# Where the blank slot rows and cleared sum tables of layer 2 are written

## The chip, the core and the metric

The kernel runs on one core of a Trainium2 chip. The metric is device time in microseconds, the median of several executions. The core has a matrix engine (PE in the profile, its weight loads PEld), a vector engine (DVE), a scalar engine (ACT), a general engine (POOL, GpSimd) and a queue engine for transfers (SP). All transfers run on the core's 16 DMA engines. SP and ACT hand over plain transfers, each with a queue of its own (q1 and q10 in the profile); POOL hands over indirect ones (q0).

## The reference, cut to what matters

Two layers, each attention over a context (B = 8 rows, T = 512 tokens, D = 256, 16 heads, context of 1024 keys) and then a mixture of experts. Layer 1 has 8 experts, each token goes to 2. Layer 2 has 64 experts, each token goes to 8, and an expert takes at most 128 tokens:

```python
x = x + attention0(layernorm(x), ctx)            # layer 1
x = x + experts0(layernorm(x))                   # 8 experts, top 2
x = x + attention1(layernorm(x), ctx)            # layer 2
x = x + experts1(layernorm(x))                   # 64 experts, top 8

# experts1, the routed part
slot = jnp.minimum(pos, CAPACITY)                # CAPACITY = 128
buf = jnp.zeros((E, CAPACITY + 1, H), x.dtype).at[e_flat, slot].set(x[tok])
gu_e = jnp.einsum('ech,ehf->ecf', buf, expert_gate_up_w)
act = _silu(gu_e[..., :I]) * gu_e[..., I:]
out_e = jnp.einsum('eci,eih->ech', act, expert_down_w)
y = out_e[e_flat, slot] * w_flat[:, None]        # dropped tokens give 0
y = y.reshape(T, TOP_K, H).sum(axis=1)
```

A slot that no token fills must hold zeros (or something that adds nothing), and the sums over a token's experts must begin from zero.

## The kernel before, in words

Each engine has its own written program, and the engines meet at semaphores. The order of work is written out by hand. It has four stages: the attention rows of layer 1 (`rows(0)`), the experts of layer 1, the attention rows of layer 2 (`rows(1)`), the experts of layer 2.

**Attention rows.** `rows(l)` runs phases r = -2 to 8. In one phase up to four rows of the batch are in work at once: row r+1 has its maxima found, row r (`row_b`) has its exponentials and weighted values computed, row r+2 gets its keys and queries, row r-1 (`row_c`) gets its output product, its layer norm, its router and its slots. `scores` of each engine loops over the chunks of 256 keys that the masks leave; inside it goes over the 16 heads h, and small pieces of the other rows' work are put between the heads. On ACT a head has two exponentials (L1248); at h = 5 follow `row_normalized` (L1201) and `front_kept` (L1178), at h = 6 `row_kept` (L1207). At the end of a phase ACT hands over the row's maxima (L1214), and `between` stores the finished row (L1287). SP loads keys (L478), stores and reloads queries (L495, L499), stores keys (L561) and values (L567).

**Slots.** POOL scatters each normalized token, with its weights and its number, into `slot_rows[l]`, one table row for each slot of an expert (L721). A row of layer 2's table is XW + 1 = 321 words: 256 of the token, 64 weights, the token's number.

**Experts of layer 1.** After `rows(0)`, POOL clears `zeros` (L759) and `blanks` (L760, L761) and then scatters 16 padding tiles (L765); the first two of them must land before SP may load the first tokens. Then a loop goes over the experts e = 0 to 7, and inside over that expert's groups of 256 tokens, called a unit here. A unit is: SP loads 256 slot rows (L631), PE transposes them (L1087, 4 instructions), gate and up products (L1097, 16), ACT takes the silu (L1296), DVE multiplies (L1749), PE does the down product (L1107, 8), DVE converts the indices (L1755) and weighs the result (L1757), and POOL adds the two halves to `row_table` with an accumulating indirect transfer each (L749). DVE may not overwrite `idx0[:, j]` before the same half's add of the unit before has landed:

```python
1753                dve.wait_ge(s["wcol0_ready"], u + 1)
1754                dve.wait_ge(added0[j], u * 16 + 16)
1755                dve.tensor_copy(idx0[:, j:j + 1], wcol0[:, 1, j, E0:E0 + 1]).then_inc(s["idx0_ready"], 1)
```

**Tables of layer 2.** ACT writes them beside these experts. Ahead of each expert's loop it hands over one store of 1284 KB into `slot_rows[1]` (L1316), whose source `blanks` holds 8 blank slot rows side by side in each of 128 partitions, and two stores of 512 KB of zeros into the two `side` tables (L1319), 2.3 MB for an expert and 18 MB in all. POOL waits for all of them before `rows(1)` (L780). Layer 2's experts load the slot rows and sum into `out` and the two `side` tables.

## Time and profile before

| | |
|---|---|
| time, median of 3 runs | 1809.91 us (1809.85 to 1815.03) |
| profiled execution: its time | 1813.24 us |
| profiled execution: span from first to last instruction | 1811.4 us, so 1.8 us lie around the span |
| PE busy | 1372.0 us (76%) |
| DVE, ACT, POOL busy | 876.7, 650.1, 725.1 us |
| attention rows of layer 1 | about 27 to 603 us |
| experts of layer 1 | about 615 to 886 us |
| attention rows of layer 2 | about 890 to 1610 us |
| experts of layer 2 | about 1610 to 1811 us |

The median is what is to be predicted. The rows further below come from the one profiled execution, so sums are made against 1813.24 us and then carried over to the median.

### The profile page before, as it was taken

The numbers are of one execution on the slowest core, as the hardware profiler recorded it, in microseconds if no ns is written. First come the engines' busy times: TensorE is split into PE (matmuls) and PEld (weight loads), VectorE is DVE, ScalarE is ACT, GpSimd is POOL, SyncE is SP. The second block draws the span as 40 slices with busy tenths as digits, with TensorE's granted clock in tenths as the row PEclk, the third lists the DMA queues.
The fourth block names the chain that finished last, engine by engine and source line by source line (L and its number), as shares of the span: only waits on it lengthen the run. The fifth ranks groups of instructions, "written<-read, shape, count | busy, mean of one in ns | idle before, by whom it ended". The sixth has DMA issues, their size and how long they took to land. (4 is left out here: it accounts for less than half of the span.)

```text
span 1811.4 us, 28832 instructions
## 1 busy us (share of the span) xinstructions
PE 1372.0 (76%) x7186; PEld 840.2 (46%) x7230; DVE 876.7 (48%) x2541; ACT 650.1 (36%) x1214; POOL 725.1 (40%) x643
## 2 busy tenths in 40 slices
PE   2679998899797288888556888989988887638850
PEld 1334455445343276677422445455454443336640
DVE  4556666665653132333235666666756642313320
ACT  1123544354344031112112564654745554113310
POOL 5110122122022553444321123745646456657671
PEclk9689999999999598999766999999999899869985
DMA  4444344634624376566545424646336232039978
GB/s 137 121 137 132 98 133 138 180 101 148 182 87 136 103 189 171 127 127 178 108 113 145 136 77 143 209 142 174 92 98 200 77 116 94 13 87 314 238 110 169
DMA packets 160662, 248.19 MB, mean 137 GB/s; under 512 B 25928, under 2 KB 127529, under 8 KB 156424
## 3 DMA queue, kind: packets, MB, share of 16 engines
q1 hardware_dynamic: 109090, 170.48, 31.7%
q0 software_dynamic: 38176, 47.72, 14.1%
q10 hardware_dynamic: 13254, 28.35, 4.3%
q8 instruction: 59, 0.97, 0.2%
q14 instruction: 83, 0.68, 0.1%
HBM read 148.14 MB, written 137.39 MB: 158 GB/s over the span
## 5 line engine op out<-in xcount | busy, mean ns | idle before, releaser
L1248 ACT ACTIVATE work<-yy 128x512 f32<-128x512 f32 x512 | 278.1, 595 | 460.0 <-PE yy L842 214.3
L1512 DVE TENSOR_REDUCE mxu<-sc 128x2 f32<-128x512 f32 x512 | 329.8, 687 | 211.9 <-PE sc L832 199.5
L721 POOL DMA_INDIRECT slot_rows<-xw_row,slots x320 | 315.3, 985 | 277.0 <-DVEq L1699 154.6
L832 PE MATMUL sc<-k_max,q_stack 96*128 96x256 bf16 (+1 forms) x1024 | 198.5, 293 | 39.7 <-DVE mxu L1512 27.0
L842 PE MATMUL yy<-q_stack,k_exp 102*128 102x512 bf16 x512 | 183.7, 399 | 8.5 <-ACT work L1248 4.1
L749 POOL DMA_INDIRECT row_table<-work,idx x72 | 111.2, 1544 | 138.2 <-DVE work L1757 115.6
L832 PEld LDWEIGHTS sc<-k_max,q_stack 96*128 96x128 bf16 (+1 forms) x1024 | 99.3, 103 | 143.4 <-DVE mxu L1512 53.2
L856 PE MATMUL mm<-work,v_now 128*32 128x512 f32 x1024 | 136.6, 617 | 0.7 <-ACT work L1248 0.4
L685 POOL TENSOR_TENSOR rstd_front<-var_front,half 128x4 f32<-128x4 f32 x16 | 21.4, 1340 | 287.8 <-DVE var_front L1432 287.8
L828 PE MATMUL sc<-fore,ident_b 128*128 x256 | 103.5, 404 | 31.2 <-DVE mxu L1512 27.9
L1097 PE MATMUL sc<-work,fore 128*128 128x256 f32 x432 | 102.0, 391 | 4.0 <-issue 3.3
L1097 PEld LDWEIGHTS sc<-work,fore 128*128 128x128 f32 x432 | 84.6, 197 | 18.5 <-issue 5.3
L842 PEld LDWEIGHTS yy<-q_stack,k_exp 102*128 102x128 bf16 x512 | 51.2, 100 | 66.9 <-ACT work L1248 31.8
L845 PE MATMUL yy<-mask,ident_b 128*128 x212 | 81.8, 386 | 0.0
L871 PE MATMUL mm<-fore,wk 128*128 128x256 f32 x128 | 41.8, 462 | 50.1 <-DMA fore<-in_ctxT 34.2
L733 POOL MEMSET ot<- 128x2048 f32 x16 | 28.9, 1806 | 122.5 <-PE sc L1079 122.5
L690 POOL TENSOR_TENSOR rstd<-var,half 128x4 f32<-128x4 f32 x16 | 16.3, 1019 | 145.2 <-DVE var L1432 145.2
L353 POOL DMA_INDIRECT side<-work,eid x42 | 64.8, 1544 | 22.7 <-DVE work L422 18.8
L903 PE MATMUL mm<-fore,wq 128*128 128x512 f32 x128 | 70.1, 674 | 4.0 <-ACT fore L1178 1.4
L1296 ACT ACTIVATE work<-sc 128x256 f32<-128x256 f32 x72 | 27.4, 384 | 122.8 <-PE sc L1097 122.8
L988 PE MATMUL sc<-xnT,mask 128*128 128x512 f32 x128 | 62.8, 613 | 9.3 <-DVE fore L1494 9.3
L1107 PE MATMUL yy<-fore,work 128*128 128x256 f32 x216 | 56.2, 406 | 16.4 <-DVE work L1749 16.2
(251 smaller groups left out, 2351.1 us busy)
## 6 DMA issues: line engine op xcount, KB each, us to landing
q_stack<-q_scratch SPq DMA_DIRECT2D x96, 256.0 KB
k_max<-k_scratch SPq DMA_DIRECT2D x102, 128.0 KB, 3.1
k_exp<-k_scratch SPq DMA_DIRECT2D x102, 128.0 KB, 2.8
q_scratch<-fore SPq DMA_DIRECT2D x96, 128.0 KB
q_stack<-in_w SPq DMA_DIRECT2D x30, 384.0 KB, 5.3
slot_rows<-work ACTq DMA_DIRECT2D x8, 1284.0 KB
work<-slot_rows SPq DMA_DIRECT2D x64, 160.5 KB, 3.8
work<-slot_rows SPq DMA_DIRECT2D x37, 265.0 KB
```

Source lines behind the costliest of these rows:

```text
L353: pool.indirect_dma_start(out=(out, *side)[e % NT], in_=eout[:, e % EO, :], in_offset=None, out_offset=bass.IndirectOffsetOnAxis(ap=eid[:, ...
L721: pool.indirect_dma_start(out=slot_rows[l], out_offset=bass.IndirectOffsetOnAxis(ap=slots[b % 2][:, t, k:k + 1].bitcast(U32), axis=0), in_ ...
L749: pool.indirect_dma_start(out=row_table[0], in_=out0[:, j, :], in_offset=None, out_offset=bass.IndirectOffsetOnAxis(ap=idx0[:, j:j + 1].bi ...
L828: pe.matmul(sc_a[v % 2], ident_b[:, :], mask_q[:, 2 * half_:2 * half_ + 2, ds(mask_keys, CH)], start=True, stop=False)
L832: last = pe.matmul(sc_a[v % 2][:, t, :], q_a[0:rows, h, columns], k_max[0:rows, h, :], start=bool(l), stop=bool(l) or t == 1)
L842: last = pe.matmul(sc_b[c], k_exp[0:ROW_END, h, c * P:(c + 1) * P], q_b[0:ROW_END, h, :], start=True, stop=bool(l))
L845: last = pe.matmul(sc_b[c], ident_b[:, :], mask0[:, ds(mask + c, 1), :].rearrange("p c t -> p (c t)"), start=False, stop=True)
L856: last = pe.matmul(m_pv[32 * j:32 * j + 32, :], v_now[:, k, 4 * g + j, :], probs[:, (4 * g + j) % RING, k, :], start=(k == 0), stop=(k == ...
L903: last = pe.matmul(kv, wq[l][:, k, m * P:(m + 1) * P], xnT_front[:, k, :], start=(k == 0), stop=(k == KD - 1))
L1097: last = pe.matmul(sc[:, half_, m * 512:m * 512 + 2 * P], gu0[e][:, k, f:f + P], xgT0[:, k, :], start=(k == 0), stop=(k == KD - 1))
L1248: act.activation(probs[:, h % RING, c, :], sc_b[c], ACT.Exp).then_inc(z["exp_done"], 1)
L1512: dve.tensor_reduce(mxu[:, 2 * (v % 2):2 * (v % 2) + 2, v // 2], sc_a[v % 2], AX.X, ALU.max).then_inc(z["a_read"], 1)
```

## The change

The 24 stores move out of the expert stage into the attention rows of layer 1. In each of the phases r = 0 to 7, ACT hands over three stores at h = 5, between `row_normalized` and `front_kept`. They need a source that is there from the beginning. So `blank` becomes the first 256 words of `blank_row`, one blank slot row of 321 words in each partition, which POOL writes in the prologue; a step of 0 in the source repeats it 8 times for the slot rows, and its first 256 words 4 times for the zeros. The sizes of the stores stay; the pieces they fall into do not: 128 x 8 pieces of 1284 bytes in place of 128 of 10272, and 128 x 4 of 1024 bytes in place of 128 of 4096. `blanks` goes, and `zeros` shrinks from 1024 words to the 256 that two small stores still need. Each set of stores waits for the set before it. SP waits for all of them before it loads the weights of the last three experts of layer 1, one of which lies over `blank_row`; POOL waits for the same count before `rows(1)` as before. One more preset transfer of one word is handed over in the prologue.

```diff
-        blank = work[:, 7680:7680 + D]
-        ones_f = work[:, 7936:7936 + P]
+        blank = work[:, 7424:7424 + D]
+        blank_row = work[:, 7424:7424 + XW + 1]
+        bo_row = work[0:1, 7748:7748 + D]
+        ones_f = work[:, 8064:8064 + P]
...
-        blanks = work[:, 3840:3840 + BLANKS * (XW + 1)].rearrange("p (e n) -> p e n", e=BLANKS)
-        zeros = ot[:, 0:2, :].rearrange("p g t -> p (g t)")
+        zeros = ot[:, 0, 0:CH]
...
                     wait_apart(sp, z["o_ps"], in_all(sp, ahead, n * B) * 2)
+                    wait_apart(sp, s["blank_filled"], sp.snap(n * (NT * B * 16) + 16))
                     for e in range(W0_FORE + 1, E0):
                         expert_weights(sp, l, e)
...
-            pool.memset(blank, 0.0).then_inc(s["tables_made"], 1)
+            pool.memset(blank_row[:, 0:XW], 0.0).then_inc(s["tables_made"], 1)
+            pool.iota(blank_row[:, XW:XW + 1].bitcast(I32), pattern=[[0, 1]], base=NTOK, channel_multiplier=1
+                      ).then_inc(s["blanks_made"], 1)
+            pool.wait_ge(s["blanks_made"], 1)
...
             pool.memset(zeros, 0.0).then_inc(s["blanks_made"], 1)
-            pool.memset(blanks[:, :, 0:XW], 0.0).then_inc(s["blanks_made"], 1)
-            pool.iota(blanks[:, :, XW].bitcast(I32), pattern=[[0, BLANKS]], base=NTOK, channel_multiplier=1
-                      ).then_inc(s["blanks_made"], 1)
...
-            pool.wait_ge(s["blank_filled"], NT * B * 16 + 32)
+            wait_apart(pool, s["blank_filled"], pool.snap(chunks(pool, 0)[0] * (NT * B * 16) + 48))
...
+                def tables_of_layer_2(b, own):
+
+                    wait_apart(act, s["blank_filled"], act.snap(own * (NT * 16) + 16) if not isinstance(own, int) else own * (NT * 16) + 16)
+                    act.dma_start(slot_rows[1].rearrange("(p e) n -> p e n", e=E1)[:, b * BLANKS:(b + 1) * BLANKS, :],
+                                  blank_row.unsqueeze(1).to_broadcast((P, BLANKS, XW + 1))).then_inc(s["blank_filled"], 16)
+                    for table in side:
+                        act.dma_start(table[b * T:(b + 1) * T, :].rearrange("(p t) n -> p t n", p=P),
+                                      blank.unsqueeze(1).to_broadcast((P, TT, D))).then_inc(s["blank_filled"], 16)
...
+                        if row_b is not None and not l and h == 5:
+                            tables_of_layer_2(row_b, in_layer(act, n, r, i))
...
             for e in range(E0):
                 n, before = steps_of_expert(act, e)
-                act.dma_start(slot_rows[1].rearrange("(p e) n -> p e n", e=E1)[:, e * BLANKS:(e + 1) * BLANKS, :], blanks
-                              ).then_inc(s["blank_filled"], 16)
-                for table in side:
-                    act.dma_start(table[e * T:(e + 1) * T, :].rearrange("(p t) n -> p (t n)", p=P), zeros
-                                  ).then_inc(s["blank_filled"], 16)
                 with act.Fori(0, n) as i:
```

How instructions stand on the engines, at three places.

ACT in a phase of layer 1's rows, before, from the normalized row of h = 5 on (`xw_row` is the normalized row, `fore` the front row, `yy` the scores, `work` the exponentials; L318 is a step of a wait):

```order
L1201 ACTIVATE xw_row<-x_row,nmr,rstd 128x256 x4
L1177 REGISTER_ALU
L1178 ACTIVATE fore<-mm 128x512
L318 REGISTER_ALU
L1247 REGISTER_ALU
L1248 ACTIVATE work<-yy 128x512
```

The same place now:

```order
L1202 ACTIVATE xw_row<-x_row,nmr,rstd 128x256 x4
L318 ISA
L1232 DMA slot_rows<-work 128x8x321
L1235 DMA side<-work 512x1x256 x2
L1178 REGISTER_ALU
L1179 ACTIVATE fore<-mm 128x512
```

Three stores and a wait stand between the normalized row and everything ACT does next, the exponentials of h = 6 included.

ACT at the first expert of layer 1, before (`steps` is the table of how many units each expert has):

```order
L1312 DMA key_scratch<-ot 3x256
L330 TENSOR_LOAD steps
L330 ISA x2
L331 TENSOR_LOAD steps
L331 ISA x2
L1316 DMA slot_rows<-work 128x2568
L1319 DMA side<-ot 128x1024 x2
L1321 UNCONDITIONAL_BRANCH
L1321 ISA
L1296 ACT_TABLE_LOAD
L1296 ACTIVATE work<-sc 128x256
```

The same place now:

```order
L1325 DMA key_scratch<-ot 3x256
L330 TENSOR_LOAD steps
L330 ISA x2
L331 TENSOR_LOAD steps
L331 ISA x2
L1329 UNCONDITIONAL_BRANCH
L1329 ISA
L1308 ACT_TABLE_LOAD
L1308 ACTIVATE work<-sc 128x256
```

The three stores are gone from here, and from the same place ahead of each of the other seven experts.

POOL between the last token scatter of layer 1 and the expert loop, before and now (`ot` holds `zeros`, `work` held `blanks`):

```order
L721 DMA slot_rows<-xw_row,slots 34816x265 x8
L759 MEMSET ot 128x1024
L760 MEMSET work 128x8x320
L761 IOTA work 128x8
L765 DMA slot_rows<-work 34816x265 x16
```

```order
L725 DMA slot_rows<-xw_row,slots 34816x265 x8
L763 MEMSET ot 128x256
L766 DMA slot_rows<-work 34816x265 x16
L330 TENSOR_LOAD steps
L330 ISA x2
```

Two of the three fills ahead of the padding scatters are gone and the third is a quarter of its size.

## Rows read from the trace of the kernel before

**Rows 1.** Busy time by stretch: us, each engine (instructions), PE clock, DMA share, GB/s.

```profile
354.00:407.00 53.00, 49.16 (x286) 26.69 (x294) 35.05 (x109) 27.95 (x54) 13.41 (x14) 0.98 0.40 123
...
626.00:883.00 257.00, 221.87 (x1010) 186.21 (x1010) 79.91 (x285) 55.84 (x114) 117.82 (x80) 0.94 0.64 154
```

**Rows 2.** Waits from 612 to 885 us: waiter, releaser, us in total, times, longest.

```profile
DVE idx L1755 <- DMA row_table<-work,idx: 95.3, 55, 8.1
```

**Rows 3.** The adds of L749: us from issue to landing.

```profile
DMA to landing us min/median/max: 3.6/3.9/10.5
```

**Rows 4.** Timeline, PE, the last undisturbed unit: start us, us, engine, line, operation.

```profile
875.68 0.60 PE L1087 MATMUL mm<-consts,work 128*128 128x128 f32 x4
...
881.30 0.60 PE L1087 MATMUL mm<-consts,work 128*128 128x128 f32 x4
```

**Rows 5.** Timeline at the beginning of an expert, 782 to 802 us.

```profile
782.82 1.54 POOL L749 DMA_INDIRECT row_table<-work,idx  x1 [1.69 <-DVE work L1757]
...
783.81 0.34 ACTq L1316 DMA_DIRECT2D slot_rows<-work  x1
...
788.81 0.60 PE L1087 MATMUL mm<-consts,work 128*128 128x128 f32 x4
...
791.59 0.15 DVE L1755 CAST idx<-wcol 128x1 int32<-128x1 f32 x1 [6.53 <-DMA row_table<-work,idx]
...
794.37 3.78 PE L1107 MATMUL yy<-fore,work 128*128 128x256 f32 x8 [4.96 <-DVE work L1749]
...
801.90 0.60 PE L1087 MATMUL mm<-consts,work 128*128 128x128 f32 x4
```

**Rows 6.** Timeline, PE: first, second and last of seven unit starts without a long stall.

```profile
818.75 0.60 PE L1087 MATMUL mm<-consts,work 128*128 128x128 f32 x4
...
825.25 0.60 PE L1087 MATMUL mm<-consts,work 128*128 128x128 f32 x4
...
857.39 0.60 PE L1087 MATMUL mm<-consts,work 128*128 128x128 f32 x4
```

**Rows 7.** Timeline, the beginning of the expert stage, 615 to 643 us.

```profile
615.03 0.95 POOL L759 MEMSET ot<- 128x1024 f32 x1 [1.68 <-issue]
...
618.42 1.00 POOL L765 DMA_INDIRECT slot_rows<-work  x1 [0.16 <-issue]
...
625.75 1.12 PE L1087 MATMUL mm<-consts,work 128*128 128x128 f32 x4 [25.99 <-DMA work<-slot_rows]
...
632.13 0.37 ACTq L1316 DMA_DIRECT2D slot_rows<-work  x1
...
634.45 1.28 ACT L1296 ACT_TABLE_LOAD   x1 [6.94 <-issue]
...
642.67 0.66 PE L1087 MATMUL mm<-consts,work 128*128 128x128 f32 x4 [0.48 <-DMA work<-slot_rows]
```

**Rows 8.** Timeline of a row phase at h = 6 and 7, 377 to 381 us.

```profile
377.52 1.10 ACT L1207 ACTIVATE xnT<-sc 128x512 f32<-128x512 f32 x2
...
379.33 1.84 PE L945 MATMUL mm<-gate,xnT 128*128 128x8 f32 x16
```

**Rows 9.** ACT's issues of the two zero stores: ns min/median/max, all 16.

```profile
L1319 ACTq DMA_DIRECT2D side<-ot x16: 450/886/1233, 632.5 to 853.6; - x16
```

**Rows 10.** SP's waits in one row phase, 354 to 410 us.

```profile
SPq L319 <- DVE fore L1473: 9.6, 1, 9.6
```

**Rows 11.** Timeline, SP: the first store of queries in the same phase.

```profile
395.65 1.88 SPq L495 DMA_DIRECT2D q_scratch<-fore  x3
```

**Rows 12.** Busy time by stretch, columns as in rows 1.

```profile
377.00:389.00 12.00, 11.94 (x76) 6.52 (x76) 5.66 (x19) 5.70 (x13) 4.10 (x5) 1.00 0.69 213
389.00:400.00 11.00, 9.11 (x58) 3.85 (x57) 10.41 (x36) 4.50 (x9) 0.00 (x0) 1.00 0.11 36
664.00:672.00 8.00, 7.44 (x37) 6.35 (x36) 1.79 (x7) 2.02 (x5) 1.94 (x2) 1.00 0.94 310
```

**Rows 13.** Issues by line, one a chunk and row, both layers.

```profile
v_scratch<-v_out SPq DMA_DIRECT2D x16, 512.0 KB
```

More of the change, by code:

```diff
@@ L194, in build @@
         tok_id = [[v[:, :, D + E0] for v in xw], [v[:, :, XW].bitcast(I32) for v in xw]]
-        bo_row = work[0:1, 7424:7424 + D]
-        blank = work[:, 7680:7680 + D]
-        ones_f = work[:, 7936:7936 + P]
+        blank = work[:, 7424:7424 + D]
+        blank_row = work[:, 7424:7424 + XW + 1]
+        bo_row = work[0:1, 7748:7748 + D]
+        ones_f = work[:, 8064:8064 + P]
         probs = work[:, 0:RING * KT * T].rearrange("p (s k t) -> p s k t", s=RING, k=KT)
@@ L454, in _ @@
                     load(table[NTOK + d * P:NTOK + (d + 1) * P, :], blank, s["table_filled"])
-            presets = (at[0]["k_spilled"], at[1]["k_spilled"], *(common[name] for name in ("v_spilled", "q_spilled", "max_rows")))
+            presets = (at[0]["k_spilled"], at[1]["k_spilled"], *(common[name] for name in ("v_spilled", "q_spilled", "max_rows")), s["blank_filled"])
             sp.wait_ge(s["consts_in"], 16)
@@ L1302, in rows @@
                     between(l, r, n, ahead)
+            act.wait_ge(s["blanks_made"], 1)
             rows(0)
@@ L1306, in _ @@
             kept0(0)
-            act.wait_ge(s["blanks_made"], 3)
+            act.wait_ge(s["blanks_made"], 2)
             past_rows = nc.s_assert_within(act.snap(chunks(act, 1)[0] * B), 0, B * NCH,
```

## The prediction

> **What bounds the kernel now.** I read the busy times by stretch first, then the waits inside the expert stage of layer 1, then its timeline, and last the timeline of one row phase, since the change takes work from the one and gives it to the other. Both stages are held by PE: it is busy 221.87 of 257 us in the experts of layer 1 and 49.16 of 53 us in a row phase [rows 1]. A stage held by PE loses time only where PE is made to wait, so the question for both places is which wait reaches PE.
>
> In the expert stage one chain comes close to PE. The weighing of a unit waits on DVE for the add of the same half one unit earlier: 95.3 us in 55 waits [rows 2]. An add lands 3.6 to 10.5 us after its issue, 3.9 in the median [rows 3]. An undisturbed unit takes 5.62 us from one transpose to the next [rows 4]. At the start of an expert it looks otherwise [rows 5]: an add is issued at 782.82, the three stores of the tables from 783.81 on, and DVE gets the index buffer back only at 791.59, 8.8 us after the issue. DVE is then late with the product, PE stands for 4.96 us, and the matmuls behind it run at the lower clock (1.2 GHz): the down product takes 3.78 us. That unit takes 801.90 - 788.81 = 13.09 us, and it is one of four of this kind. While such a set of stores is under way the 16 DMA engines are 0.94 busy at 310 GB/s for 8 us [rows 12]. So the stores reach PE, through the adds.
>
> **Term 1, the expert stage without the stores.** From the first transpose at 625.75 [rows 7] to the last at 881.30 [rows 4] are 255.6 us for 36 units.
> - The first two units take 642.67 - 625.75 = 16.9 us. ACT's three issues begin at 632.13, and the table load that the first silu needs follows at 634.45 [rows 7]; without them it moves up by 2.3 us, and PE waits for this silu. That makes 14.6 us. The lower clock there comes from the pause before the stage, which stays.
> - The other 34 units: at best 5.62 us each plus 0.9 us at each of the 7 beginnings of an expert, where DVE and POOL read their step counts: 825.25 - 818.75 = 6.50 against 5.62 [rows 4, 6]. That is 191.1 + 6.3 = 197.4 us. At worst they go as the best longer stretch with stores in it goes now, six units from 818.75 to 857.39 in 38.6 us, 6.44 each [rows 6], an expert's start included: 219.0 us. I take 6.2 us a unit, 210.8 us, nearer to the upper end, because the 5.62 is seen only in short stretches after a unit at the lower clock, in which the adds can catch up, while the adds' own loop is as long: landing 3.9 [rows 3], the conversion and weighing some 0.6, and the way back to POOL behind the other half's 1.54 us issue.
> - Stage: 14.6 + 210.8 = 225.4 us, a gain of 30.2 us; ends 212.0 and 233.6 us, gains of 43.6 and 22.0.
>
> **Term 2, the start of that stage.** POOL's fills begin at 615.03, the first padding scatter at 618.42 [rows 7]: 3.4 us. What stays is a fill of 256 words, about 0.5 us with its wait, worked out from 0.95 us for 1024 words with room for a fixed part. PE waits 26 us for the load behind these scatters, so all of it counts: 2.9 us gained, at least 0 if something beside it ends as late.
>
> **Term 3, the row phases.** Here the change adds. The masks leave one chunk for a row: the values are stored 16 times for 8 rows in 2 layers [rows 13]. So each set is written once, 8 sets in all; the bytes do not grow.
> ACT stands still while it hands over. One store into the slot rows takes 0.34 us at 783.81 [rows 5], the two zero stores 0.45 to 1.23 us each, 0.89 in the median [rows 9]: 0.34 + 2 x 0.89 = 2.1 us, less a little for medians of a skewed pair; I take 2.0 us a phase. Queued behind it on ACT are the second front transpose's copy, the exponentials of h = 6 and `row_kept`; for these PE waits. ACT is full at this point: the last piece of `row_kept` ends at 377.52 + 1.10 = 378.62, and PE's router product starts at 379.33 [rows 8]. The cover is 0.7 us. So PE loses 1.3 us a phase, and since PE holds the phase, the end moves by as much: 8 x 1.3 = 10.4 us. Lower end 0: ACT's sequencer may hand over while the four instructions of the normalized row still run. Upper end: three issues of 1.23 us, 3.7 us, less 0.7, times 8 = 24 us.
> The transfers themselves I cost at nothing, and this is their cover: between the keys stored and reloaded and the queries stored, SP waits 9.6 us for DVE [rows 10], and the DMA engines are 0.69 busy from 377 to 389 us and 0.11 busy from 389 to 400 [rows 12]. A set is 0.94 x 8 = 7.5 us of all 16 engines, other traffic included; 0.31 x 12 = 3.7 us are free in the first stretch, the rest takes 4 us more, to about 393, and the queries are stored from 395.65 on [rows 11]. If the small pieces make a set twice as long, that cover is gone and the second half of it stands beside the queries' way out and back.
> The Trainium skill speaks against this term: its page "DMA: Bandwidth & Descriptors", section "Issuing engines are not separate DMA queues", says that transfers of all issuing engines run on the same 16 DMA engines and interleave. By that rule the set would hold up the row phase's transfers as it holds up the adds; the rows on SP's wait and the DMA shares say that nobody waits there.
>
> **The rest costs nothing.** SP's new wait stands ahead of the last weights, over 20 us after the last set; behind it are only these weights, for experts 5 to 7. POOL's fill and index column in the prologue and SP's sixth preset lie beside DVE's work on the chunk counts, for which all engines wait in the prologue. POOL's wait before the rows of layer 2 is met long before.
>
> **The sum.** -30.2 - 2.9 + 10.4 = -22.7 us. Against the profiled execution, 1813.24 us, that is 1790.5; against the median of the runs, 3.3 us lower, 1787.2. The ends of the terms together: -46.5 us (1763) and +2 us (1812).
>
> **Rivals.**
> 1. *The rows hide it and the units run clean.* Units at 5.62 us and a row cost of 0 to 3 us: -44 us, 1766. For it: ACT waits for PE right after h = 7, so it has time in the phase as a whole. Against it: ACT is full exactly there. The same section of the Trainium skill calls the time to hand over a transfer usually small beside the transfer itself; by this rule the term would be near this case. Chance 0.13.
> 2. *The adds' own loop makes the stalls.* If the long stalls at the beginning of an expert come from POOL draining its adds and reading step counts, and not from the stores, they stay. Then only 2.3 and 2.9 us are gained and 10.4 lost: +5.2 us, 1815, down to 1806 if the shorter excesses still shrink. For it: every one of the four long stalls is within two units of an expert's beginning, where both happen. Against it: the beginning in [rows 6] passes without one, and the landing of 8.8 us [rows 5] is no matter of POOL's. Chance 0.10.
> 3. *ACT is held by its own first store.* The last issue of a set takes up to 1.23 us where the one before takes 0.45 [rows 9], so it is already held by 0.78 us, with 256 pieces ahead of it. Now 1536 pieces are ahead. If the hold grows with the pieces, it is 4.7 us, ACT stands 2.0 - 0.8 + 4.7 = 5.9 us, PE loses 5.2 us a phase, 41.6 us in all: 1809.9 - 33.1 + 41.6 = 1818.4, slower than before. It decides from 4.8 us of standing a phase, where 8 x 4.1 us eat terms 1 and 2, 33.1 us. Against it: the bytes are the same. Chance 0.13.
>
> **How the numbers follow.** Forecast 0.64 (1772 to 1802), rivals 0.13, 0.10 and 0.13. A measurement can tell 0.3%, 5.4 us, from no change. Faster by more: forecast and rival 1, 0.77. Within: rival 2, 0.10. Slower by more: rival 3, 0.13. The range of 8 in 10 is 1767 to 1808: it takes in the forecast, half of rival 1 and the milder parts of the other two.
>
> **What would show it.** Right: the adds' longest landing falls from 10.5 us to near 5, no unit after the second takes over 8 us, the stage lasts about 225 us from first to last transpose, the first transpose comes about 3 us sooner after the last token scatter, and each row phase is 1 to 2 us longer with the extra wait of PE at the router product. Wrong: units that stay above 6.4 us without any store beside them (term 1), a row phase longer by over 3 us with ACT's third issue stretched (rival 3), or SP's 9.6 us gone and PE waiting for queries at the beginning of a phase (the transfers' cover).

## The result and the profile after

The changed kernel takes 1789.5 us in the median of 6 runs (1782.5 to 1796.8), the kernel before 1809.6 in the same comparison: a ratio of 0.989 with a 95% interval of 0.986 to 0.993. Two further comparisons of the same pair, shown below, gave 0.988 (0.985 to 0.991) and 0.988 (0.985 to 0.992), so the change gains 20 to 21.5 us. The forecast was 1787.2 us, a gain of 22.7.

The profiled execution of after has a span of 1790.3 us, 21.1 us below the profiled one of before. Three marks cut both spans into four pieces: ACT's last row store of the attention (line 1287 before, 1299 after), the first transpose of the expert stage and the last one.

| piece | before, us | after, us | difference | forecast |
|---|---|---|---|---|
| start to the last row store | 596.1 | 605.9 | +9.8 | +10.4 |
| row store to the first transpose | 29.7 | 27.0 | -2.7 | -2.9 |
| first to last transpose, 36 units | 255.6 | 227.4 | -28.2 | -30.2 |
| last transpose to the end | 930.1 | 930.1 | 0.0 | 0 |

This looks like a forecast that came true in every term. The first line is not what it seems. In most row phases PE never waits behind the three stores, and about 5 of the 9.8 us come about in a single phase; both are shown below.

The busy times by stretch of after, for a row phase and for the expert stage, answer to [rows 1]:

```profile
354.00:416.00 62.00, 55.86 (x342) 29.72 (x338) 41.45 (x124) 27.67 (x55) 15.20 (x15) 1.00 0.60 177
633.00:865.00 232.00, 214.03 (x1012) 180.06 (x1012) 78.69 (x289) 55.88 (x114) 119.07 (x81) 0.99 0.53 90
```

In the expert stage PE's busy time falls from 221.87 to 214.03 us, because the granted clock rises from 0.94 to 0.99: what goes is the standing and also the slow matmuls behind it. The DMA share falls from 0.64 to 0.53, and in a row phase it is now 0.60, against 0.44 to 0.49 in the four phases of 61 to 65 us behind the first row store of the kernel before. The waits of the expert stage and the landing of the adds answer to [rows 2, 3]. Waits, 626 to 905 us:

```profile
DVE idx L1763 <- DMA row_table<-work,idx: 90.9, 63, 2.6
...
PE yy L1108 <- DVE work L1757: 13.3, 22, 1.2
```

The adds of line 753, from issue to landing:

```profile
DMA to landing us min/median/max: 3.6/3.8/4.8
```

DVE's wait for the index buffer adds up to about as much as before (90.9 against 95.3 us), and that is no contradiction: the longest one is 2.6 us instead of 8.1, and it was behind the long ones that PE stood for up to 5.0 us; behind a wait of DVE's product it now stands for 1.2 us at most. The longest landing is 4.8 us instead of 10.5.

The adds were not the only way by which the stores reached PE. In the stage of the kernel before, 640 to 880 us, PE also waits four times for the load of a unit's slot rows:

```profile
PE yy L1107 <- DVE work L1749: 21.2, 14, 5.0
PE mm L1087 <- DMA work<-slot_rows: 6.4, 4, 4.0
```

In the same stretch of after the second line is gone. The prediction named the adds alone; they are the larger part.

The timeline of the stage's beginning and its last transpose answers to [rows 4, 7]:

```profile
624.74 0.31 POOL L763 MEMSET ot<- 128x256 f32 x1 [1.58 <-issue]
625.50 0.98 POOL L766 DMA_INDIRECT slot_rows<-work  x1 [0.45 <-issue]
...
632.87 1.12 PE L1088 MATMUL mm<-consts,work 128*128 128x128 f32 x4 [23.29 <-DMA work<-slot_rows]
...
639.27 1.28 ACT L1308 ACT_TABLE_LOAD   x1 [4.65 <-issue]
...
646.85 0.60 PE L1088 MATMUL mm<-consts,work 128*128 128x128 f32 x4
...
860.23 0.60 PE L1088 MATMUL mm<-consts,work 128*128 128x128 f32 x4
```

POOL's fill has shrunk to 0.31 us, and the first padding scatter follows 0.76 us after the fill begins instead of 3.39. The table load comes 6.40 us after the first transpose instead of 8.70, which is the 2.3 us of the three issues. The first two units take 646.85 - 632.87 = 13.98 us, the other 34 take 213.38 us, 6.28 each, and none of these is over 7.06 us.

### The profile page after: what moved, and what is told of

Read it like the earlier page. It is cut to its first block and busy times, and to the rows that moved or that the text cites. A ratio compares the mean times of both kernels' runs of the same rounds, so it can differ in the third digit from the quotient of the medians.

```text
span 1790.3 us, 28901 instructions
## 1 busy us (share of the span) xinstructions
PE 1371.4 (77%) x7230; PEld 836.0 (47%) x7230; DVE 875.3 (49%) x2541; ACT 650.7 (36%) x1214; POOL 721.7 (40%) x642
## 5 line engine op out<-in xcount | busy, mean ns | idle before, releaser
L846 PE MATMUL yy<-mask,ident_b 128*128 x256 | 99.6, 389 | 0.0
L989 PE MATMUL sc<-xnT,mask 128*128 128x512 f32 x128 | 62.9, 613 | 9.3 <-DVE fore L1502 9.3
L981 PE MATMUL sc<-xnT,mask 128*128 128x512 f32 x128 | 63.9, 623 | 0.7 <-ACT work L1227 0.7
```

What stands on the lines that cost most here:

```text
L846: last = pe.matmul(sc_b[c], ident_b[:, :], mask0[:, ds(mask + c, 1), :].rearrange("p c t -> p (c t)"), start=False, stop=True)
L981: last = pe.matmul(t_gate, gu_s[:, k, j * P:(j + 1) * P], xnT[:, k, :], start=(k == 0), stop=(k == KD - 1))
```

## The experiments

Each of the first four differs from the changed kernel by a few lines, and all four ran on one chip, where the kernel before took 1809.8 us (median of 19 runs). Each mark below is from the one profiled execution of its kernel.

### Where the gain comes from: both places, few bytes, small pieces

**e1_both** writes the tables in the row phases and once more beside the experts as the kernel before does. It also has the fills of `blanks` and `zeros` back, and ahead of the loop over the experts a wait for the stores of the row phases. Of each edit the lines that matter are shown.

```
+                act.dma_start(slot_rows[1].rearrange("(p e) n -> p e n", e=E1)[:, e * BLANKS:(e + 1) * BLANKS, :], blanks
+                              ).then_inc(s["blank_filled"], 16)
+                for table in side:
+                    act.dma_start(table[e * T:(e + 1) * T, :].rearrange("(p t) n -> p (t n)", p=P), zeros
+                                  ).then_inc(s["blank_filled"], 16)
```

> The changed kernel, with the old stores written a second time beside the experts of layer 1 (old sizes, old fills, after the row phases have written the same tables). It does both, so each cost should stand by itself. Theory (the stores reach PE through the adds, 28.2 us of the stage; POOL's fills 2.7 us): the expert stage of layer 1 from first to last transpose goes from 227.4 back to 250 to 256 us, the first transpose stands 22 to 23 us after the first of the last token scatters instead of 19.6, and the whole is 1817 to 1821 us. Rival (the stage was long before for another reason, for instance a chance order of its adds): the stage stays under 240 us and the whole under 1806 us.

1815.0 us, ratio 1.0025 (1.0006 to 1.0044): the whole gain is gone. It had been expected at 1817 to 1821. The expert stage lasts 252.3 us, the last row store comes at 602.1. Its waits and its adds:

```profile
DVE idx L1773 <- DMA row_table<-work,idx: 96.2, 63, 7.0
...
PE yy L1112 <- DVE work L1767: 25.6, 16, 4.9
```

```profile
DMA to landing us min/median/max: 3.7/3.9/9.4
```

So the gain comes from the absence of these stores and of their fills ahead of the stage (row store to first transpose is 29.7 us again). The kernel is 5.2 us slower than the one before (1.1 to 8.0), and this is what the row phases' stores, the longer prologue and the added wait cost together. The first two units take 19.7 us here against 16.9 in the kernel before, so a part of the 5.2 is the wait's. The 10.4 us that the prediction gave the row phases lie outside this interval.

**e2_few_bytes_beside_experts** keeps the three issues beside each expert but lets each carry only 128 pieces of 8 bytes.

```
+                act.dma_start(slot_rows[1].rearrange("(p e) n -> p e n", e=E1)[:, e * BLANKS, 0:2], zeros[:, 0:2]
+                              ).then_inc(s["blank_filled"], 16)
+                for table in side:
+                    act.dma_start(table[e * T:(e + 1) * T, :].rearrange("(p t) n -> p t n", p=P)[:, 0, 0:2], zeros[:, 0:2]
+                                  ).then_inc(s["blank_filled"], 16)
```

> The changed kernel, with three more stores handed over by ACT ahead of each expert of layer 1, of 128 pieces of 8 bytes each: ACT's handing over is back, the bytes are not. Theory (bytes on the DMA engines delay the adds): stage 227 to 232 us, whole 1789 to 1795 us. Rival (ACT standing for 2 us in front of each expert's first silu makes the stalls): stage 245 us or more, whole 1807 us or more.

1790.2 us, ratio 0.990 (0.987 to 0.993), as the changed kernel. The expert stage lasts 230.1 us. Its longest unit but for one takes 7.25 us; that one is the second (12.06 us), because this kernel's ACT comes to its first table load 9.9 us after the first transpose instead of 6.4, its three issues and a wait ahead of it. Apart from this unit, handing three stores over at the start of an expert costs nothing that can be seen here (the 34 units behind it take 6.21 us each); the long units come from what the stores move. With e1 this settles the second rival: POOL drains its adds and reads its step counts in e2 as ever, and the stalls do not come.

**e3_small_pieces_beside_experts** is e1 with the stores beside the experts cut into pieces of 1284 and 1024 bytes, written from one repeated row, as the change writes them in the row phases. In e1, as in the kernel before, they go out as 128 pieces of 10 KB and 256 of 4 KB. The bytes are the same.

```
+                act.dma_start(slot_rows[1].rearrange("(p e) n -> p e n", e=E1)[:, e * BLANKS:(e + 1) * BLANKS, :],
+                              one_blank.unsqueeze(1).to_broadcast((P, BLANKS, XW + 1))).then_inc(s["blank_filled"], 16)
+                for table in side:
+                    act.dma_start(table[e * T:(e + 1) * T, :].rearrange("(p t) n -> p t n", p=P),
+                                  zeros.unsqueeze(1).to_broadcast((P, TT, D))).then_inc(s["blank_filled"], 16)
```

> The changed kernel, with the full stores written once more beside the experts of layer 1, but in small pieces of 1284 and 1024 bytes from a repeated row, as the change writes them in the row phases. Theory (the load on the 16 engines counts, not the size of a piece): as in the run with the old form beside the experts, stage 248 to 258 us, whole 1812 to 1820 us. Rival (an add waits for pieces of 10272 bytes ahead of it on each engine, and the small pieces let it through): stage under 240 us, whole under 1802 us.

1833.0 us, ratio 1.0125 (1.0105 to 1.0146): 18 us above e1. The expert stage lasts 270.1 us against 252.3. Both expectations missed: the size of a piece does count, and the small ones do harm. One expert's beginning in its timeline:

```profile
837.41 0.43 ACTq L1334 DMA_DIRECT2D slot_rows<-work  x1
837.87 2.42 ACTq L1337 DMA_DIRECT2D side<-ot  x2
...
839.99 1.54 POOL L754 DMA_INDIRECT row_table<-work,idx  x1 [1.69 <-issue]
...
846.64 0.15 DVE L1773 CAST idx<-wcol 128x1 int32<-128x1 f32 x1 [7.73 <-DMA row_table<-work,idx]
...
849.41 3.59 PE L1112 MATMUL yy<-fore,work 128*128 128x256 f32 x8 [5.46 <-DVE work L1767]
```

And the busy times in slices of 3 us, of e3 and, behind a set of e1, of e1; the last two columns are the DMA share and the GB/s:

```profile
840.00:843.00 3.00, 2.78 (x13) 2.09 (x12) 0.00 (x0) 0.77 (x2) 1.53 (x1) 1.00 1.09 303
843.00:846.00 3.00, 0.66 (x4) 0.42 (x4) 0.00 (x0) 0.60 (x1) 0.00 (x0) 0.97 1.13 233
846.00:849.00 3.00, 0.00 (x0) 0.00 (x0) 0.80 (x4) 0.00 (x0) 0.96 (x1) 0.50 1.01 283
```

```profile
825.00:828.00 3.00, 3.00 (x17) 2.58 (x15) 0.58 (x2) 0.77 (x2) 2.68 (x2) 1.00 0.98 409
828.00:831.00 3.00, 2.48 (x13) 2.04 (x12) 0.84 (x3) 0.60 (x1) 0.00 (x0) 1.00 1.06 330
831.00:834.00 3.00, 3.00 (x16) 2.59 (x15) 1.27 (x5) 0.77 (x2) 0.00 (x0) 1.00 0.70 151
```

The engines are full in both, but with the small pieces they move 233 to 303 GB/s instead of 330 to 409, and stay full longer. So the change did two opposite things: it made the stores slower for the DMA engines, and it put them where nobody waits for one transfer of 4 us. The first alone costs 18 us in the old place.

### What the row phases pay

**e4_few_bytes_in_rows** hands three stores over in every row phase with as many pieces as the change, but of 8 bytes each (below the first of them), and writes the tables beside the experts as e1 does.

```
-                    act.dma_start(slot_rows[1].rearrange("(p e) n -> p e n", e=E1)[:, b * BLANKS:(b + 1) * BLANKS, :],
-                                  blank_row.unsqueeze(1).to_broadcast((P, BLANKS, XW + 1))).then_inc(s["blank_filled"], 16)
+                    act.dma_start(slot_rows[1].rearrange("(p e) n -> p e n", e=E1)[:, b * BLANKS:(b + 1) * BLANKS, 0:2],
+                                  blank_row[:, 0:2].unsqueeze(1).to_broadcast((P, BLANKS, 2))).then_inc(s["blank_filled"], 16)
```

> The stores beside the experts of layer 1 as before the change, and in the row phases the three stores at the same place, with the same number of pieces (1024, 512, 512) but 8 bytes in each: ACT's handing over without the bytes. To be compared with the kernel before (last store of a layer 1 row at 596.1 us) and with the run that does both in full (near 606). Theory (ACT standing for 2.5 us a phase is what costs 9.8 us): last row stored at 603 to 608 us, whole 1817 to 1821 us. Rival (the bytes cost it, by holding up keys and queries): last row stored at 595 to 599 us, whole 1808 to 1812 us.

1814.9 us, ratio 1.0028 (1.0011 to 1.0046), the same as e1 with its full stores. In the profiled executions its last row store comes at 597.3 us, e1's at 602.1. The median lies between the two expectations, the row store within that of the bytes. The medians say that the bytes in the row phases cost nothing; the traces say up to 5 us; the two are within each other's scatter.

The timeline of ACT in a row phase of the changed kernel shows why the handing over costs so little there:

```profile
191.78 1.08 ACT L1258 ACTIVATE work<-yy 128x512 f32<-128x512 f32 x2 [0.64 <-PE yy L846]
192.56 0.38 ACTq L1232 DMA_DIRECT2D slot_rows<-work  x1
192.75 0.60 ACT L1202 ACTIVATE xw_row<-x_row,nmr,rstd 128x256 f32<-128x256 f32 x1
192.97 0.61 ACTq L1235 DMA_DIRECT2D side<-work  x1
193.24 0.60 ACT L1202 ACTIVATE xw_row<-x_row,nmr,rstd 128x256 f32<-128x256 f32 x1
193.61 1.45 ACTq L1235 DMA_DIRECT2D side<-work  x1
193.73 1.08 ACT L1202 ACTIVATE xw_row<-x_row,nmr,rstd 128x256 f32<-128x256 f32 x2
195.18 0.60 ACT L1179 ACTIVATE fore<-mm 128x512 f32<-128x512 f32 x1 [0.36 <-issue]
...
196.62 1.11 ACT L1208 ACTIVATE xnT<-sc 128x512 f32<-128x512 f32 x2
```

The three issues take 2.5 us, between the 2.0 of the forecast and its upper end of 3.7, but they run in ACT's sequencer while the four instructions of the normalized row, already handed to the engine, still run. The engine itself stands 0.36 us. From the start of the exponentials ahead to the start of `row_kept` it is 196.62 - 191.78 = 4.84 us. In the timeline of the kernel before these exponentials start here, and `row_kept` at 377.52 [rows 8]:

```profile
373.14 1.09 ACT L1248 ACTIVATE work<-yy 128x512 f32<-128x512 f32 x2 [0.63 <-remote]
```

That makes 4.38 us, 0.46 less, and 0.46 us are within the cover of 0.7: PE does not wait behind this set.

It does behind others. The last set (r = 7) has no front row between the normalized row and the exponentials, ACT stands 0.62 us, and PE waits at the router product, in each of the six traces with the full stores at this place in the rows (the three of the changed kernel, e1, e2 and e3). Here it is in e8_after_again, the changed kernel once more; the kernel before has no such wait in this phase:

```profile
553.89 1.92 PE L946 MATMUL mm<-gate,xnT 128*128 128x8 f32 x16 [0.46 <-ACT xnT L1208]
```

And in the third set of the first trace of after the issues take 4.0 us instead of 2.5, ACT stands 1.83 us, and PE waits twice:

```profile
254.94 2.17 ACTq L1235 DMA_DIRECT2D side<-work  x1
...
257.15 1.36 ACTq L1235 DMA_DIRECT2D side<-work  x1
258.62 0.60 ACT L1179 ACTIVATE fore<-mm 128x512 f32<-128x512 f32 x1 [1.83 <-issue]
```

```profile
259.76 0.39 PE L843 MATMUL yy<-q_stack,k_exp 102*128 102x512 bf16 x1 [0.54 <-ACT work L1258]
...
261.28 2.43 PE L946 MATMUL mm<-gate,xnT 128*128 128x8 f32 x16 [0.42 <-issue]
```

Right behind it the granted clock falls (the last three columns are clock, DMA share and GB/s):

```profile
256.00:262.00 6.00, 5.05 (x34) 3.05 (x31) 3.17 (x5) 4.17 (x9) 4.61 (x6) 1.00 1.10 264
262.00:269.00 7.00, 7.00 (x30) 3.15 (x29) 1.67 (x4) 1.47 (x4) 1.69 (x2) 0.54 1.01 319
```

This is the phase of 66.7 us that is met again below. Why the issues were held longer there is open. Over the six traces there are 36 sets between the first and the last of each; behind 34 of them PE does not wait for ACT, behind the two others (this one and the second set of e1) it waits 0.96 and 0.42 us.

In e4 the third issue takes 0.65 us instead of 1.45, with as many pieces ahead of it:

```profile
254.86 0.65 ACTq L1239 DMA_DIRECT2D side<-work  x1
```

So what holds that issue are the bytes of the stores before, and not the number of their pieces; with that the third rival falls as it was put.

Where nothing runs beside the handing over, ACT does stand. The first row has no normalized row to cover it:

```profile
135.20 1.08 ACT L1258 ACTIVATE work<-yy 128x512 f32<-128x512 f32 x2 [0.64 <-PE yy L846]
135.79 0.42 ACTq L1232 DMA_DIRECT2D slot_rows<-work  x1
136.26 3.64 ACTq L1235 DMA_DIRECT2D side<-work  x2
140.01 0.60 ACT L1179 ACTIVATE fore<-mm 128x512 f32<-128x512 f32 x1 [3.73 <-issue]
```

PE waits 1.35 us behind it, and 0.45 to 1.62 us in the other traces with full stores. With 8 bytes in each piece (e4) ACT still stands 2.64 us here and PE waits 0.26.

What shows in every row phase is on SP. Its issues of the keys' stores (count, then ns min/median/max), first in a second trace of the kernel before (e9_before_again, below), then in after:

```profile
L561 SPq DMA_DIRECT2D k_scratch<-fore x16: 631/654/757, 256.8 to 444.0; - x16
```

```profile
L561 SPq DMA_DIRECT2D k_scratch<-fore x16: 694/1300/3971, 257.0 to 451.0; - x16
```

And SP's waits in about four row phases, 226 to 476 us, again of the second trace of before and of after:

```profile
SPq L319 <- DVE fore L1473: 33.6, 4, 9.2
...
SPq L319 <- DMA k_scratch<-fore: 10.5, 4, 3.5
```

```profile
SPq L319 <- DMA k_scratch<-fore: 18.1, 4, 4.9
SPq L319 <- DVE fore L1481: 14.1, 4, 7.1
```

The keys now go out and come back beside the set of stores, SP is held while it hands the keys' stores over (up to 3.97 us for one that takes 0.65), and of its 8.4 us of waiting for the queries in each phase 3.5 are left. The Trainium skill, "DMA: Bandwidth & Descriptors", section "Issuing engines are not separate DMA queues", says that transfers of all issuing engines share the same 16 DMA engines. The rows agree: while ACT's set is under way, SP's stores take up to 3.97 us to hand over instead of 0.65.

Three kernels were then run on one chip, where the kernel before took 1804.4 us (median of 11 runs), to tell ACT's standing from the transfers by handing the stores over at another place or from another engine; the changed kernel ran beside them once more. None of them moves one thing alone: with the place of the handing over the time of the transfers moves too.

**e6_act_after_head_2**: ACT hands over, three heads earlier, where the DMA engines are nearly idle.

```
-                        if row_b is not None and not l and h == 5:
+                        if row_b is not None and not l and h == 2:
```

> The changed kernel with ACT handing the stores over after head 2 instead of head 5, some 11 us earlier in the phase, where the DMA engines are idle for about 12 us (DMA row of a phase: nine slices at 0 ahead of the keys stored). Theory transfers: SP's keys stored take 3.4 us again instead of 9.4, each undisturbed phase falls from 61.9 to 61.0 us, last row store 597 to 600, total 1782 to 1786. Theory ACT: there is no normalized row beside which the handing over could be hidden, ACT stands 2.5 us before the keys' copies, and the last row store is as late as now or later, 604 to 612, total 1788 to 1796.

**e5_sp_after_keys** and **e7_sp_before_keys**: SP hands over and ACT doesn't, in e5 just ahead of the queries, in e7 behind the load of `v_now`, ahead of SP's long wait for the keys (the wait in the middle line is e7's alone).

```
+                        if row_b is not None and not l:
+                            wait_apart(sp, z["b_scores"], past("b_scores", u_b * UNITS + 6))
+                            tables_of_layer_2(row_b, own_b)
```

> The changed kernel with one thing moved: in each row phase SP hands over the three stores, between the values kept (v_scratch) and the queries stored, and ACT hands over none. Up to now two things could make the changed kernel's row phases longer: ACT's standing (last row store 9.8 us later than in the kernel before), or the transfers, which push SP's keys stored and read back (SP's wait for DVE's queries fell from 37.3 us in four phases to 14.1, and DVE then waits 4.5 us instead of 3.6 for the next x_front). Theory ACT: the last row store comes back to 596 to 599 us, total 1780 to 1784. Theory transfers: the row store stays at 600 to 606, total 1786 to 1792, or worse, since a set now stands directly ahead of the queries' way out and back, which has less room than the keys' way: up to 1800. Expert stage as in the changed kernel, 227 us, by both.

> SP hands the stores over behind the load of v_now, after the scores of head 2, ahead of its 19 us wait for the keys: the idle stretch of the DMA engines, and no engine stands. Both theories expect the best of the placements here: each undisturbed phase 61.0 us, last row store 596 to 599 us, expert stage 227 us, total 1780 to 1784, which would beat the changed kernel by 5 to 9 us. If the row store stays at 602 to 606, neither the standing nor the collision with the keys is what the rows pay for.

**e8_after_again** is the changed kernel.

> The changed kernel once more, unchanged, to see how far stage times scatter from one execution to the next: total 1787 to 1792; undisturbed row phase 61.8 to 62.0 us, last row store 600 to 606, expert stage 225 to 229 us. If the last row store comes out at 600 or less, at least 4 us of the 9.8 us seen in the first trace were clock dips and not the change.

| kernel | us, median | ratio to before | last row store | expert stage | SP waits for queries / keys, 226 to 476 us |
|---|---|---|---|---|---|
| e5, SP ahead of the queries | 1783.0 | 0.987 (0.984 to 0.989) | 600.6 | 225.5 | 23.5 / 10.9 |
| e6, ACT after head 2 | 1791.8 | 0.992 (0.989 to 0.994) | 616.1 | 226.1 | 31.4 / 10.3 |
| e7, SP ahead of the keys | 1780.2 | 0.987 (0.984 to 0.989) | 599.9 | 223.9 | 39.8 / 8.9 |
| e8, changed kernel | 1783.1 | 0.988 (0.985 to 0.991) | 597.9 | 223.6 | 9.6 / 18.1 |

e6 speaks for the theory of ACT's standing and against that of the transfers. The collision with the keys is gone (SP's waits are those of the kernel before), and yet the median is 8.7 us above that of the changed kernel beside it; the two intervals just touch (0.989 to 0.994 and 0.985 to 0.991). The waits of PE in its row phases, 226 to 538 us, have a line that the traces of the other kernels do not have there:

```profile
PE mm L881 <- ACT fore L1159: 5.4, 4, 2.0
```

It is ACT's copy that stands behind the handing over. PE waits for it four times, 0.5 to 2.0 us, 1.35 in the mean, which is near the 1.3 us a phase of the prediction, in a place where nothing covers the handing over. By the medians the 8 sets cost 1.1 us each. The row store of 616.1 us is no measure of it: this execution is the slowest of e6's six (1801.7 us), with phases of 66.9 and 68.3 us at granted clocks of 0.94 and 0.93. These are the two phases in which the wait is longest, 2.0 and 1.9 us.

e5 falls between the two theories (row store 600.6, total within the range for ACT's standing), e7 beats the changed kernel by 2.9 us where 5 to 9 were expected, and e8 is below its expected 1787 to 1792 us, on a chip where the kernel before is 5 to 6 us faster too. By the medians, moving the stores away from the keys saves 0 us (e5) to 2.9 us (e7), within the intervals.

**e9_before_again**, **e10_after_third** and **e11_sp_before_keys_again** ran together on a third chip (kernel before 1810.4 us, median of 17 runs).

> The kernel before once more, unchanged, on one chip with the two that follow, so that the row phases of before and after can be told apart on the same chip: the first trace of after had its last row store 9.8 us later than before, the second only 1.8 us, with undisturbed phases of 61.2 us against 61.0. Ratio to before 1.000; last row store 594 to 598 us; expert stage 253 to 258 us.

> The changed kernel a third time. Theory small rows (the rows pay some 2 to 4 us in all, the rest of the 9.8 us were clock dips): last row store 596 to 601 us, total 20 to 23 us below the kernel before of this chip. Theory of the prediction (10.4 us): last row store 604 us or more, total 17 to 19 us below it.

> SP hands over, in the idle stretch ahead of the keys, again, to see whether it beats the changed kernel on the same chip: medians 2 to 4 us below it if the keys' late way (SP waits 18 us for k_scratch instead of 9 in four phases) and the standing in the first phase (3.6 us) cost anything; within 1 us of it if they cost nothing.

| kernel | us, median | ratio to before | last row store | row store to first transpose | expert stage |
|---|---|---|---|---|---|
| e9, kernel before | 1811.6 | 1.000 (0.998 to 1.002) | 598.0 | 29.7 | 254.9 |
| e10, changed kernel | 1788.9 | 0.988 (0.985 to 0.992) | 600.5 | 27.0 | 225.5 |
| e11, as e7 | 1786.0 | 0.987 (0.984 to 0.990) | 597.5 | 27.1 | 225.8 |

With these there are two traces of before and three of after. The last row store: 596.1 and 598.0 before, 605.9, 597.9 and 600.5 after, means of 597.0 and 601.4, so 4.4 us later and not 9.8. The means mix chips (e8 has no trace of before on its own); the one pair known to be on one chip, e9 and e10, differs by 2.5 us. The row phases of e1, e2 and e3 are the changed kernel's too: with their 602.1, 599.7 and 604.8 the mean of six is 601.8, 4.8 us later. The first trace of after has a phase of 66.7 us, at a granted clock of 0.95; the same phase in e8 takes 61.3:

```profile
226.00:292.00 66.00, 59.14 (x338) 30.79 (x338) 41.27 (x124) 27.95 (x54) 15.19 (x15) 0.95 0.58 164
```

```profile
224.00:285.00 61.00, 55.33 (x336) 29.90 (x338) 41.18 (x124) 27.94 (x54) 15.20 (x15) 1.00 0.60 179
```

Phases with a dip of the clock occur in traces of both kernels, at places that change from one execution to the next (the kernel before has one of 64.5 us at 0.96, where PE waits for DVE at its beginning). But not all of them are chance beside the change: in the first trace of after, in the second set of e1, in the last set of e8 and in e6 the clock falls right behind PE's wait for ACT. In the last sets of the five other traces the same 0.46 us pass without a fall, so that the wait brings the dip is likely and not shown. Of the first four phases behind the first row store, those at a granted clock of 1.00 take 61.0 to 62.1 us in the two traces of before (five of them, mean 61.5) and 61.2 to 62.8 in the three of after (nine, mean 61.8). That is 0.3 us a phase, and this scatters too. The phase with the last set is cleaner: 35.4 us in both traces of before and in e5, e7 and e11, where SP hands over, 36.1 in all traces with ACT's full stores but e8, which has 37.7 with the clock's fall.

By the medians the change gains 21.5 us here, within the range of small row costs (20 to 23), but the interval, 15 to 27 us, holds that of 10.4 us (17 to 19) as well. What speaks against 10.4 is the row store, 600.5 where 604 or more was expected, and the interval of e1. e7 and e11 are each 2.9 us below the changed kernel on their chip, and their intervals overlap with its. It is likely the better placement, and this is not shown.

## Why the prediction was right, and where it was not

- **What bounds the kernel, and how the stores reach PE:** right. Stores back beside the experts bring back adds that land after 9.4 us and the stage of 252.3 us (e1); the same issues with hardly any bytes do not (e2). A smaller second way, the load of the slot rows with 6.4 us of PE's waits, was not named. The stretch of 53 us read as a row phase was most of one; a phase takes 61.
- **Term 1, the expert stage, 225.4 us:** right in size and in its parts. (Units above 10 us were five, at four experts' beginnings, and not four.) Three traces give 227.4, 223.6 and 225.5 us, mean 225.5. The first two units were put at 14.6 us and took 14.0, 14.2 and 14.0. The 34 others were put at 6.2 us each and took 6.28, 6.16 and 6.22. The choice of 6.2 between 5.62 and 6.44 rested on the adds' own loop being as long as a unit, and the waits that stay fit it: DVE's for the adds, 90.9 us with none over 2.6, and PE's for DVE, 13.3 us.
- **Term 2, the fill ahead of the padding, -2.9 us:** right; 29.7 us became 27.0 in all three traces, -2.7.
- **Term 3, the row phases, +10.4 us:** wrong, though the first trace shows +9.8. The step that failed is "So PE loses 1.3 us a phase", with ACT's 2.0 us of standing less 0.7 us of cover, times 8. The way is the right one: where the handing over is not covered, PE waits behind ACT, at the router product too. What is wrong is that this happens in every phase. In the six sets between the first and the last the issues as a rule take 2.5 us together but overlap with the normalized row, the engine stands 0.36 us, `row_kept` comes 0.46 us later, and the cover takes that. It is what the term's own lower end had named, and I put the value at the sum of the issues because I had rows for their lengths and none for what runs beside them. PE's waits behind ACT add up to 0.9 us (e3) to 2.8 us (the first trace) over all eight sets, most of it in the first and the last. In place of 10.4 the last row store comes 4.4 us later in the mean; the longer fill of the prologue has 0.4 of it (ACT's first table load comes at 26.5 instead of 26.1 us), the first set 0.5 to 1.6, the phase of the last set 0.7. The remainder isn't settled. The 9.8 us of the first trace have some 5 us from one phase in which the predicted wait did come, 0.96 us of it, and the clock then fell.
- **The transfers at nothing, with SP's wait as cover:** nearly right, and closer than thought. They do hold up the keys' way, SP's wait for the queries fell from 8.4 us a phase to 3.5 (to 2.4 and less in other traces of it), and what was left was enough. By the medians the bytes cost nothing (e4 against e1), and moving the stores to SP ahead of the keys saves 2.9 us (e7, e11), which is not clear of the scatter.
- **Rival 1** (rows hide it, units at 5.62): its first half came about, the second did not. **Rival 2** (POOL's own stalls): refuted by e2. **Rival 3** (ACT held by its first store, by the number of pieces): refuted; the third issue takes 1.45 us and not 4.7, and e4 shows that the number of pieces is not what holds it. A longer hold does happen, in the first set and, rarely, in another.
- **The total:** the forecast of 22.7 us is 1 to 2.6 us above what the three comparisons of medians gave. The terms as measured in the means of the traces, -29.8, -2.7 and +4.4, make -28, as the mean spans do (1811.3 and 1783.8). The medians say 20 to 21.5. The profiled executions of before happened to lie 1.5 and 3.3 us above their medians and those of after 1.4 us below in the mean, which takes up 4 us of it; in which stage the other executions are slower can't be read, since they have no trace. So that the total came out within 3 us is in part luck: the third term was too large by about as much as the medians fall short of the traces.

## What to carry to other kernels

In this kernel a bulk store did harm where somebody waited for small transfers with a loop hardly longer than their own way (adds landing in 3.9 us, a unit of 5.62), and little where the waits on transfers had slack. Ask that of both places, not only how busy the DMA engines are. When an engine hands stores over, look at what it has just been given: issues behind four instructions already under way made it stand 0.36 us and, in 34 of 36 sets, made PE wait for nothing, the same issues ahead of a copy that PE waits for made PE wait 0.5 to 2.0 us. And a single trace of each kernel can't tell the cost of a stage to within 5 us here. Take a second one, and look into the phase that differs before calling the difference scatter: in the one of 66.7 us the rows show ACT held and PE waiting just ahead of the clock's fall.

## What was not expected of the hardware

- Pieces of 1284 and 1024 bytes instead of 10 and 4 KB lengthened the expert stage by 17.8 us for the same bytes (e3 against e1): the DMA engines were as full, at 233 to 303 GB/s instead of 330 to 409.
- An issue can be held for as long as 3.97 us on one engine (SP's keys' stores, 0.65 us otherwise) by stores that another engine has handed over, and the hold goes by their bytes: with 8 bytes in each piece it is gone (617 to 757 ns in e4).
- Short waits of PE can be followed by a fall of its granted clock, to 0.54 for 7 us behind waits of 0.54 and 0.42 us (262 to 269 us of the first trace of after). Behind the last set's wait of 0.46 us it fell in one trace of six.
